# One fp32 injection of gate inputs per 16 steps, no staging in SBUF or by GpSimd, and output gates in a PSUM bank of their own

## The chip, the cores and the metric

One core of one Trainium2 chip. The metric is the device time of one execution in microseconds. TensorE is called PE, its weight loads PEld, VectorE DVE, ScalarE ACT, GpSimd POOL, and SyncE, which here only issues DMAs, SP.

## The reference, cut to what matters

Batch 2, sequence 1024, width 256. Two residual layers, one behind the other:

```python
# layer 0: LSTM over 1024 steps, H = 256
x_proj = x @ Wx + b
h_bar = x_proj[t] + prev_h @ Wh            # [2, 1024]: i, f, o, g
next_c = sigmoid(f) * prev_c + sigmoid(i) * tanh(g)
next_h = sigmoid(o) * tanh(next_c)
x = x + hs
# layer 1: causal attention, 16 heads of 16, one image key and value ahead of the 1024 word keys
qkv = x @ c_attn_w + c_attn_b
attn = softmax(q k^T / 4 + causal + mask)
x = x + (attn v) @ c_proj_w + c_proj_b
```

All in fp32. h0 and the image vector are the same input, `cond_1024` [2, 256].

## The kernel before, in words

The recurrence is a chain of 1024 steps, and the attention is laid into its gaps. The sequence is cut into 8 phases of 128 positions; a phase has 8 bodies of 16 steps. Body n of phase ph runs 16 recurrence steps (`st` 0 to 15) and, from phase 1, the attention of tile n (four heads of one batch row) for the 128 queries of the phase before. Each engine has its own instruction stream, written out by hand step by step; a semaphore per kind of event is the only order between them. After phase 7 the function `last_body` computes the attention of the last 128 queries, without recurrence.

One step, on the four 32-row groups of the PE array (`tile_position=(0, 32*j)`): the 1024 gate columns are split into two halves b of 128 columns for each group j, of which 96 are i, f and g (`IFG`) and 32 are o. Half b has the PSUM bank `gp[b]`, of which two rows per group are used.

- PE adds h (two columns, the batch, as the stationary operand) times `Wh` onto the gate inputs. `group` (L485) issues four products, one for each j; each fp32 product becomes two instructions. The order is: half 0 with h of half 0; the first 64 columns of half 1 with it; wait for h of half 1; half 0 with it (`g_ready[0]`); the other 64 columns of half 1 with h of half 0; half 1 with h of half 1 (`g_ready[1]`).
- DVE transposes i, f, g of half 0 (L1059), o of half 0 (`transpose_outs`, L1056), i, f, g of half 1 (L1062); computes the new c of half 0 (`new_c`, L1046, one multiply-and-reduce and one read of the accumulator per batch row), transposes o of half 1, computes the new c of half 1; and at the end h of each half (L1068).
- ACT computes the tanh of the gates (L885) and of o and c (L893), two instructions each.
- After the step's share of attention, PE waits for the output transposes (`t_done`) and *injects* the gate inputs of the next step: `inject` multiplies a 0/1 matrix `pick` (two columns) with 128 rows of gate inputs in bf16, 4 products for each half. It starts the accumulation in `gp[b]`.

The gate inputs x @ Wx + b come in chunks of 64 steps (128 rows of 1024), 16 in all. PE computes them in phase 0, one product of 256 columns a step (L629), DVE adds the bias into `xps` every second step (L1087), POOL splits each piece of 256 columns into three bf16 parts with four tensor_tensor instructions (`split`, L407 to L414), SP stores the parts in DRAM and later loads 8 steps of them at a time (`stage_gate_inputs`) into one of two buffers `xp_st`. SP also copies x for these products to a staging buffer.

The attention of a tile uses one bank, `misc`, for small products in a fixed order (`misc_use`), the banks `S[0..3]` for scores, and `PV` for the sums over V. K and V of all tiles lie in `kv_all`. For each tile SP copies its weights, x, K and V to the staging buffers `wst`, `x1st`, `kst`, `vst`; POOL rounds the old keys to fp32r in `k_r` (L435; L462 in the last part), copies the biases (`bst`, L439) and the image's key and value. In phases 1 to 4, PE issues a product of no use in some steps (`keep_warm`, L592). At steps 7 and 15 DVE adds h/2 to x (L1123). At step 9 PE transposes the maxima into `misc` and DVE makes `q_head` in four instructions (L1137).

Of the kernel before, what the change touches and what calls it, by code (L numbers as in the profile page):

```python
# [23 lines left out]
F32 = mybir.dt.float32  # L24
# [6 lines left out]
P = 128  # L31
# [12 lines left out]
ROWS = STEPS // 2 * BATCH  # L44
PARTS = 3
# [4 lines left out]
CHUNKS = SEQ // XCH  # L50
MASK_ROW, MAX_ROW = HDIM, HDIM + 1
# [8 lines left out]
def lstm_attention(nc, x_t, wx, wh, b_x, h0, w_qk, b_qk, w_v, b_v, w_p, b_p, w_uk, b_uk, w_uv, b_uv,  # L60
                   mask, ident_in, pick_in, sel_in, tri_in, tri_t_in, head_col, out):
    ctx = ExitStack()
    with ctx:
# [6 lines left out]
        def sem(name):  # L70
            return ctx.enter_context(nc.semaphore(name))


        xp_dram = nc.dram_tensor("gate_inputs", (SEQ * BATCH // ROWS, PARTS, ROWS, GATES * D), BF16,
                                 kind="Internal").ap()
# [3 lines left out]
        Wx = sb("Wx", [P, KT, GATES * D])  # L79
        Wh = sb("Wh", [P, KT, GATES * D])  # L80
        bx = sb("bx", [P, GATES * D])
# [7 lines left out]
        Buk = sb("Buk", [1, TILES, P])  # L89
        Buv = sb("Buv", [1, TILES, P])  # L90
# [10 lines left out]
        xp_st = [sb(f"xp_st{i}", [P, GATES * D], BF16) for i in range(2)]  # L101
        pick = sb("pick_rows", [P, ROWS], BF16)
        pickf = sb("pick_rows_f32", [P, ROWS])
        zero = sb("zero", [P, 1])
        x_st = sb("x_st", [P, 2, KT, XCH * BATCH])
# [8 lines left out]
        ring = sb("h2_ring", [P, STEPS, KT, BATCH])  # L114

        X1 = [sb(f"x1_{i}", [P, KT, BATCH, BLOCK]) for i in range(2)]
        xp_parts = sb("xp_parts", [P, PARTS, GATES * D], BF16)
# [6 lines left out]
        wst = sb("wst", [P, 2, KT, P])  # L124
        bst = sb("bst", [2, 2, P])
        x1st = sb("x1st", [P, KT, BLOCK])
        kst = sb("kst", [P, SEQ])
        vst = sb("vst", [P, PHASES, P])

        Wuk = kst[:, :].rearrange("p (k t m) -> p k t m", k=KT, t=TILES)  # L130
        Wuv = vst[:, :, :].rearrange("p (k t) m -> p k t m", k=KT)
        kimg_st = sb("kimg_st", [P, QUADS])
        vimg_st = sb("vimg_st", [QUADS, P])
        qT = sb("qT", [P, BLOCK])
        q_r = sb("q_rounded", [P, BLOCK], F32R)
        k_r = sb("k_rounded", [P, SEQ], F32R)
# [5 lines left out]
        xps = PT[:, 0, :, :].rearrange("p k q -> p (k q)")  # L142
# [8 lines left out]
        PV = bank("pv_ps")  # L151
        misc = bank("misc_ps")

        def sems(text):
            return [sem(name) for name in text.split()]

        loaded_first, loaded, ones_set, scaled, ready = sems("loaded_first loaded ones_set weights_scaled prologue_done")
        xp_mm, xp_add, img_mm, img_copied, img_made, masks_made = sems("xp_mm xp_add img_mm img_copied img_made masks_made")
        kst_half_in = [sem(f"kst_half_in{c}") for c in range(2)]
        xp_split, xp_out = sems("xp_split xp_out")  # L160
        x_in = [sem(f"x_in{u}") for u in range(2)]
        xp_in = [sem(f"gate_inputs_in{i}") for i in range(2)]
        x1_evac, wst_in, x1st_in, kst_in, vst_in, k_stored, out_stored = sems(
            "x1_evac wst_in x1st_in kst_in vst_in k_stored out_stored")
        last_scores, last_max, k_rounded, bst_ready, kimg_ready, vimg_ready, vimg_used = sems("last_scores last_max k_rounded bst_ready kimg_ready vimg_ready vimg_used")
# [3 lines left out]
        max0_done, max_done, mt_done, pv_ready, oT_ready, OT_ready = sems(  # L169
            "max0_done max_done mt_done pv_ready oT_ready OT_ready")  # L170
        g_ready, ifg_done, t_done, th_done, c_done, tc_done, h_done = [
            [sem(f"{name}{b}") for b in range(KT)]
            for name in ("g_ready", "ifg_done", "t_done", "th_done", "c_done", "tc_done", "h_done")]
# [5 lines left out]
        FIRST = [(Wx[:], wx), (xT[:, :, 0:FIRST_X, :], x_t[:, :, 0:FIRST_X, :]), (bx[:, :], b_x.partition_broadcast(P)),  # L179
                 (condT[:], h0), (pickf[:], pick_in), (Wh[:], wh)]  # L180
# [17 lines left out]
        def wait(eng, semaphore, count):  # L198

            if not (isinstance(count, int) and count <= 0):  # L200
                eng.wait_ge(semaphore, count)

        def misc_use(ph, n, new, old, name):


# [51 lines left out]
        def _(sp):  # L257
            for dst, source in FIRST:
                sp.dma_start(dst, source).then_inc(loaded_first, 16)
# [20 lines left out]
            for u in range(2):  # L280
                stage_x(u, 1 + u)
# [1004 lines left out]
```

## Time and profile before

| | us |
|---|---|
| median of 3 runs (lowest to highest) | 2598.97 (2596.06 to 2601.93) |
| profiled execution | 2603.3 |
| its span in the profile | 2601.5 |
| mean granted PE clock | 0.986 of full |

The span runs from the first to the last instruction of the core. In 40 slices of it, PE is busy for 70% and more in all but the first, DVE for 60 to 80% in all but the first and the last three. POOL is busy for 30 to 50% in the first six slices and hardly afterwards. The chain of work that ended last lies for 67% on PE and for 27% on DVE. The largest groups of instructions are the Wh products (L485, 1112.9 us of PE), the multiplies of `new_c` (548.2 us of DVE), the tanh of the gates (436.0 us of ACT) and the scores (L526, 356.0 us of PE). DMAs move 110.99 MB.

### The profile page before, as it was taken

What the parts mean: (1) busy time and instruction counts of PE and PEld (TensorE: products, weight loads), DVE (VectorE), ACT (ScalarE), POOL (GpSimd) and SP (SyncE); (2) the same over time, 40 slices, a digit from 0 to 9 for tenths busy, and PEclk for the clock granted to TensorE, in tenths of its full rate; (3) what the DMA queues carried; (4) which work ended last, traced back from release to release, by engine and by line L of the source; (5) the groups of instructions that cost most, each with busy time, mean ns of one, the idle gap of its engine ahead of it and who ended that gap; (6) DMA issues with size and microseconds to landing.
All of it is one profiled execution on the core that took longest, in us unless ns stands there. A gap on an engine that the chain in (4) does not pass through costs nothing.

```text
span 2601.5 us, 138937 instructions
## 1 busy us (share of the span) xinstructions
PE 2367.6 (91%) x57464; PEld 1700.0 (65%) x57464; DVE 1941.0 (75%) x15710; ACT 1109.4 (43%) x4931; POOL 289.2 (11%) x527
## 2 busy tenths in 40 slices
PE   4878889999999999999999999999999999999898
PEld 2444466666666666666676666766776777777666
DVE  4777767777777777777777778887788778777443
ACT  1333334444444444444444444444544454454232
POOL 3455430000000000000000000000000000000110
PEclk8999989999999999999999999999999999998899
DMA  4211110000100010110111111111111111111111
GB/s 154 62 51 50 53 53 21 26 24 24 34 30 26 29 33 28 34 34 31 37 36 33 38 40 37 34 42 38 44 39 44 39 47 40 45 46 35 61 70 59
DMA packets 79209, 110.99 MB, mean 43 GB/s; under 512 B 8718, under 2 KB 45966, under 8 KB 78195
## 3 DMA queue, kind: packets, MB, share of 16 engines
q1 hardware_dynamic: 78580, 102.11, 11.7%
q8 instruction: 455, 7.45, 1.2%
q14 instruction: 174, 1.43, 0.2%
HBM read 21.07 MB, written 15.47 MB: 14 GB/s over the span
## 4 chain that ended last, share of the span: by engine, by line
PE 67%; DVE 27%; issue 4%; ACT 2%; DMA 1%; POOL 0%; SPq 0%; DVEq 0%; POOLq 0%
PE gates_ps L485 35%; PE scores_ps L526 12%; DVE products L1046 6%; DVE gates_t L1059 4%; DVE state L1056 4%; DVE gates_t L1062 4%; PE scores_ps L514 2%; DVE q_head L1137 2%; PE misc_ps L643 2%; DVE mx L1035 2%; DVE h_ring L1068 2%; ACT tanh_oc L893 2%; PE misc_ps L644 1%; PE misc_ps L661 1%; PE misc_ps L704 1%
## 5 line engine op out<-in xcount | busy, mean ns | idle before, releaser
L485 PE MATMUL gates_ps<-Wh,h_ring 128*2 128x128 f32 (+1 forms) x40960 | 1112.9, 252 | 35.9 <-DVE h_ring L1068 31.4
L885 ACT ACTIVATE state<-gates_t 128x6 f32<-128x6 f32 x2048 | 436.0, 213 | 1132.4 <-DVE gates_t L1059 1018.9
L485 PEld LDWEIGHTS gates_ps<-Wh,h_ring 128*2 128x2 f32 x40960 | 772.7, 84 | 164.4 <-DVE h_ring L1068 68.0
L1046 DVE CUSTOM_DVE_ANT_1 products<-state 128x4 f32<-128x4 f32 x4096 | 548.2, 171 | 3.2
L1059 DVE STREAM_TRANSPOSE gates_t<-gates_ps 128x96 f32<-128x96 f32 x1024 | 288.4, 282 | 342.5 <-PE gates_ps L485 326.0
L893 ACT ACTIVATE tanh_oc<-state 128x4 f32<-128x4 f32 x2048 | 421.2, 206 | 174.6 <-DVE state L1046 57.5
L1068 DVE SCALAR_TENSOR_TENSOR h_ring<-tanh_oc 128x2 f32<-128x2 f32 x2048 | 364.4, 178 | 164.6 <-ACT tanh_oc L893 146.1
L485 PE MATMUL gates_ps<-xp_st,pick_rows 128*2 128x128 bf16 x8200 | 294.7, 218 | 139.5 <-DVE state L1056 108.4
L1056 DVE STREAM_TRANSPOSE state<-gates_ps 128x32 f32<-128x32 f32 x2048 | 392.9, 192 | 0.0
L526 PE MATMUL scores_ps<-q_head,kst 128*128 128x128 f32 x2304 | 356.0, 291 | 19.6 <-DVE q_head L1137 18.2
L526 PEld LDWEIGHTS scores_ps<-q_head,kst 128*128 128x128 f32 x2304 | 290.0, 192 | 97.3 <-issue 58.6
L1046 DVE DVE_READ_ACCUMULATOR2_ANT state<- 128x1 f32 x4096 | 336.2, 82 | 0.0
L485 PEld LDWEIGHTS gates_ps<-xp_st,pick_rows 128*2 128x2 bf16 x8200 | 124.7, 79 | 316.7 <-issue 253.5
L1062 DVE STREAM_TRANSPOSE gates_t<-gates_ps 128x96 f32<-128x96 f32 x1024 | 283.2, 277 | 3.5 <-PE gates_ps L485 3.5
L1035 DVE TENSOR_REDUCE mx<-scores_ps 128x1 f32<-128x512 f32 (+3 forms) x320 | 161.5, 523 | 0.0
L876 ACT ACTIVATE PT<-scores_ps 128x512 f32<-128x512 f32 (+3 forms) x320 | 146.6, 458 | 5.4 <-PE scores_ps L529 3.8
L447 POOL COPY kimg_st<-KIMG 128x4 f32<-128x4 f32 x56 | 10.4, 185 | 991.8 <-PE misc_ps L536 991.8
L514 PE MATMUL scores_ps<-k_rounded,q_rounded 32*128 32x512 f32 (+3 forms) x320 | 116.6, 430 | 0.3 <-POOL k_rounded L435 0.3
L629 PE MATMUL scores_ps<-Wx,x_st 128*128 128x256 f32 x256 | 90.0, 433 | 0.0
L542 PE MATMUL pv_ps<-PT,vst 128*32 128x128 f32 x2304 | 89.6, 279 | 0.3 <-issue 0.3
L643 PE MATMUL misc_ps<-x,wst 128*128 128x128 f32 x448 | 79.7, 300 | 0.0
L643 PEld LDWEIGHTS misc_ps<-x,wst 128*128 128x128 f32 x448 | 58.4, 190 | 25.0 <-issue 25.0
(143 smaller groups left out, 1892.8 us busy)
## 6 DMA issues: line engine op xcount, KB each, us to landing
wst<-Wqk SPq DMA_DIRECT2D x65, 256.0 KB, 2.4
gate_inputs<-xp_parts SPq DMA_DIRECT2D x51, 256.0 KB
xp_st<-gate_inputs SPq DMA_DIRECT2D x130, 96.0 KB, 2.0
x1st<-x SPq DMA_DIRECT2D x64, 128.0 KB, 2.2
kst<-kv_all SPq DMA_DIRECT2D x24, 256.0 KB, 2.3
vst<-kv_all SPq DMA_DIRECT2D x8, 512.0 KB, 2.9
kv_all<-kst SPq DMA_DIRECT2D x56, 64.0 KB, 1.8
vst<-kv_all SPq DMA_DIRECT2D x8, 448.0 KB, 3.1
```

Source lines behind the costliest of these rows:

```text
L485: last = mm(gp[b][LANES * j:LANES * j + BATCH, lo:hi], lhsT, rhs[:, at + lo:at + hi], start=start, stop=stop, skip_group_check=True, tile_ ...
L514: last = mm(bank[:, 0:nb * BLOCK], q_r[quad(j), :], k_r[quad(j), c * BLOCK:(c + nb) * BLOCK], start=True, stop=c + nb < total, skip_group_ ...
L526: last = mm(o, kst[:, kb * BLOCK:(kb + 1) * BLOCK], q_head[:, j, :], start=True, stop=kb != total - 1, skip_group_check=True)
L643: mm(misc[:, 0:BLOCK], wst[:, which, k, :], X1[cur][:, k, n // TILES, :], start=k == 0, stop=False)
L885: nc.scalar.activation(gates[:, b, :, 0:O_AT].rearrange("p r g -> p g r"), Tsb[b][:, :].rearrange("p (g r) -> p g r", g=O_AT)[:, :, 0:BATC ...
L893: nc.scalar.activation(TOC[b][:, :, :], oc[:, :, b, 0:BATCH], ACT.Tanh).then_inc(tc_done[b], 1)
L1035: return v.reduce_max(mx[:, j, at:at + 1], S[j][:, 0:min(CHUNK, B - c) * BLOCK], AX)
L1046: last = v.tensor_tensor_reduce(out=products[b][:, r, :].rearrange("p (a k) -> p a k", a=2), in0=state[:, now, at:at + 8].rearrange("p (a ...
L1056: v.transpose(state[:, nxt, at:at + LANES], gp[b][:, IFG:HALF]).then_inc(t_done[b], 1)
L1059: v.transpose(Tsb[0][:, :], gp[0][:, 0:IFG]).then_inc(ifg_done[0], 1)
L1062: v.transpose(Tsb[1][:, :], gp[1][:, 0:IFG]).then_inc(ifg_done[1], 1)
L1068: v.scalar_tensor_tensor(ring[:, st, b, :], TOC[b][:, 0, :], 1.0, TOC[b][:, 1, :], ALU.add, ALU.mult).then_inc(h_done[b], 1)
```

## The change

1. *Injection.* The gate inputs stay fp32. `inject` writes those of 16 steps at once: `pick` now has 32 columns, so the two rows of each step lie in their own PSUM rows, 32 per group. It is issued once a body, after step 15. The contraction is over the 32 rows of the body (`tile_position=(32*i, 32*j)`).
2. *Recurrence products.* Since row pair st of the banks belongs to step st, the stationary operand of step st is h of steps 0 to st of the body, 2(st+1) columns; the rows before st collect sums that nothing reads again. `ring` now holds h with steps side by side, two bodies in turn. ACT and DVE read the columns 2 st and 2 st + 1 of the transposed tiles; c is kept in the same way.
3. *Output gates.* They leave `gp[0]` and `gp[1]` for a bank `gp_o` (in the place of `PV`). The order on PE is: i, f, g of both halves with h of half 0; wait; i, f, g of half 0, then of half 1 with h of half 1; then the output gates of both halves, with h of half 0 and of half 1. DVE transposes half 0, half 1, then both halves' output gates in one instruction, then computes c of half 0 and 1.
4. *No staging.* PE, ACT and DVE read `kv_all`, `KIMG`, `VIMG`, `Wqk`, `Bqk`, x and `X1` where they lie. `k_r` holds the rounded keys of all eight tiles, written once by ACT. POOL keeps one memset. SP stores a chunk of gate inputs as fp32 and loads it whole, 64 steps at a time; chunk 0 stays in SBUF. `Wx`, `bx` and the image weights lie in parts of `kv_all` that are not yet used.
5. *Banks.* The sums over V go to `misc`; the maxima are transposed into `S[0]`; the products of `keep_warm` go to `S` banks.
6. *Start.* The first loads have two semaphores: DVE waits for Wx, x, bx, h0 and pick before it scales Wx, and for Wh later. Memsets come first, three casts move to step 0 of body 4.

```diff
-        def group(b, lhsT, rhs, start, stop, lo=0, hi=HALF):
+        def group(b, st, lhsT, rhs, start, stop, first_row=0):
                 for j in range(QUADS):
                     at = j * D + b * HALF
-                    last = mm(gp[b][LANES * j:LANES * j + BATCH, lo:hi], lhsT, rhs[:, at + lo:at + hi],
-                              start=start, stop=stop, skip_group_check=True, tile_position=(0, LANES * j))
+                    last = mm(gp[b][LANES * j:LANES * j + BATCH * (st + 1), 0:IFG], lhsT, rhs[:, at:at + IFG],
+                              start=start, stop=stop, skip_group_check=True, tile_position=(first_row, LANES * j))
                 return last
-            def inject(step):
-                half, k = divmod(step, STEPS // 2)
+            def output_gates(st, lhsT, rhs, start, stop, first_row=0):
+                gates = rhs.rearrange("p (j b c) -> p j b c", j=QUADS, b=KT)
+                for j in range(QUADS):
+                    o = gp_o[LANES * j:LANES * j + BATCH * (st + 1), 0:KT * LANES].rearrange("r (b c) -> r b c", b=KT)
+                    last = mm(o, lhsT, gates[:, j, :, IFG:HALF], start=start, stop=stop, skip_group_check=True,
+                              tile_position=(first_row, LANES * j))
+                return last
+            def inject(g):
+                chunk, i = divmod(g, CHUNK_GROUPS)
+                rows = slice(ROWS * i, ROWS * (i + 1))
                 for b in range(KT):
-                    group(b, pick[:, BATCH * k:BATCH * k + BATCH], xp_st[half], True, False)
+                    group(b, STEPS - 1, pick[rows, :], xp_st[chunk % 2][rows, :], True, False, ROWS * i)
+                output_gates(STEPS - 1, pick[rows, :], xp_st[chunk % 2][rows, :], True, False, ROWS * i)
...
-                        h = [ring[:, (st - 1) % STEPS, k, :] for k in range(KT)]
+                        h = [ring[:, n % 2, k, 0:st + 1, :].rearrange("p t b -> p (t b)") for k in range(KT)]
                         pe.wait_ge(h_done[0], t + st + 1)
-                        group(0, h[0], Wh[:, 0], False, False)
-                        group(1, h[0], Wh[:, 0], False, False, 0, HALF // 2)
+                        group(0, st, h[0], Wh[:, 0], False, False)
+                        group(1, st, h[0], Wh[:, 0], False, False)
                         pe.wait_ge(h_done[1], t + st + 1)
-                        group(0, h[1], Wh[:, 1], False, True).then_inc(g_ready[0], 1)
-                        group(1, h[0], Wh[:, 0], False, False, HALF // 2, HALF)
-                        group(1, h[1], Wh[:, 1], False, True).then_inc(g_ready[1], 1)
+                        group(0, st, h[1], Wh[:, 1], False, True).then_inc(g_ready[0], 1)
+                        group(1, st, h[1], Wh[:, 1], False, True).then_inc(g_ready[1], 1)
+                        output_gates(st, h[0], Wh[:, 0], False, False)
+                        output_gates(st, h[1], Wh[:, 1], False, True).then_inc(o_ready, 1)
...
-                    if lstm:
-                        nxt = (st + 1) % STEPS
-                        if nxt == 0:
-                            pe.wait_ge(xp_in[0], 16 * (BODIES * ph + n + 2))
-                        if nxt == STEPS // 2:
-                            pe.wait_ge(xp_in[1], 16 * (BODIES * ph + n + 1))
-                        for b in range(KT):
-                            pe.wait_ge(t_done[b], t + st + 1)
-                        inject(nxt)
+                    if lstm and st == STEPS - 1 and BODIES * ph + n + 1 < BODIES * PHASES:
+                        chunk, group_in_chunk = divmod(BODIES * ph + n + 1, CHUNK_GROUPS)
+                        if chunk and not group_in_chunk:
+                            pe.wait_ge(xp_in[chunk % 2], 16 * ((chunk + 1) // 2))
+                        for b in range(KT):
+                            pe.wait_ge(ifg_done[b], t + st + 1)
+                        pe.wait_ge(o_done, t + st + 1)
+                        inject(BODIES * ph + n + 1)
...
-                        dve.wait_ge(g_ready[0], t + st + 1)
-                        v.transpose(Tsb[0][:, :], gp[0][:, 0:IFG]).then_inc(ifg_done[0], 1)
-                        transpose_outs(0)
-                        dve.wait_ge(g_ready[1], t + st + 1)
-                        v.transpose(Tsb[1][:, :], gp[1][:, 0:IFG]).then_inc(ifg_done[1], 1)
-                        new_c(0)
-                        transpose_outs(1)
-                        new_c(1)
+                        for b in range(KT):
+                            dve.wait_ge(g_ready[b], t + st + 1)
+                            v.transpose(Tsb[b][:, :], gp[b][:, 0:IFG]).then_inc(ifg_done[b], 1)
+                        dve.wait_ge(o_ready, t + st + 1)
+                        v.transpose(state[:, nxt, OUTS_AT:CELL_AT], gp_o[:, 0:KT * LANES]).then_inc(o_done, 1)
+                        new_c(0)
+                        new_c(1)
...
-                        nc.scalar.activation(k_r[:, (B - 1) * BLOCK:B * BLOCK], misc[:, 0:BLOCK], ACT.Copy)
-                        nc.scalar.activation(kst[:, (B - 1) * BLOCK:B * BLOCK], misc[:, 0:BLOCK],
+                        nc.scalar.activation(k_r[:, n, (B - 1) * BLOCK:B * BLOCK], misc[:, 0:BLOCK], ACT.Copy)
+                        nc.scalar.activation(kv_all[:, n, (B - 1) * BLOCK:B * BLOCK], misc[:, 0:BLOCK],
                                              ACT.Copy).then_inc(misc_free, 1)
...
-                    bank = S[0] if st in (8, 9) else PV
+                    bank = S[{8: 1, 9: 1, 10: 1, 11: 2, 12: 3}.get(st, 0)]
```

## Rows read from the trace of the kernel before

**Rows 1.** The page: busy time, share of the span, instructions of each engine.
```profile
PE 2367.6 (91%) x57464; PEld 1700.0 (65%) x57464; DVE 1941.0 (75%) x15710; ACT 1109.4 (43%) x4931; POOL 289.2 (11%) x527
```

**Rows 2.** Stretches: length, busy time (instructions) by engine, clock, DMA share, GB/s.
```profile
39.44:364.47 325.03, 260.71 (x6416) 150.94 (x6404) 255.95 (x1889) 106.50 (x512) 160.72 (x253) 1.00 0.17 50
364.47:2408.93 2044.46, 1932.04 (x49513) 1416.45 (x49502) 1602.10 (x13640) 947.11 (x4288) 95.23 (x220) 0.99 0.11 35
2408.93:2601.50 192.57, 167.55 (x1511) 126.92 (x1499) 73.38 (x157) 54.28 (x129) 20.17 (x32) 0.93 0.18 64
```

**Rows 3.** Timeline of one step of phase 0: start, duration, engine, line, what.
```profile
209.56 0.28 DVE L1059 STREAM_TRANSPOSE gates_t<-gates_ps 128x96 f32<-128x96 f32 x1 [0.52 <-PE gates_ps L485]
209.75 0.30 PEld L629 LDWEIGHTS scores_ps<-Wx,x_st 128*128 128x128 f32 x2 [0.22 <-issue]
209.77 0.17 DVE L1056 STREAM_TRANSPOSE state<-gates_ps 128x32 f32<-128x32 f32 x1
209.89 0.28 DVE L1062 STREAM_TRANSPOSE gates_t<-gates_ps 128x96 f32<-128x96 f32 x1
210.12 0.16 DVE L1046 CUSTOM_DVE_ANT_1 products<-state 128x4 f32<-128x4 f32 x1
210.46 0.17 DVE L1046 CUSTOM_DVE_ANT_1 products<-state 128x4 f32<-128x4 f32 x1
210.65 0.16 DVE L1068 SCALAR_TENSOR_TENSOR h_ring<-tanh_oc 128x2 f32<-128x2 f32 x1
210.87 1.06 PE L485 MATMUL gates_ps<-Wh,h_ring 128*2 128x128 f32 x40
210.99 0.16 DVE L1068 SCALAR_TENSOR_TENSOR h_ring<-tanh_oc 128x2 f32<-128x2 f32 x1 [0.17 <-ACT tanh_oc L893]
211.67 0.28 DVE L1059 STREAM_TRANSPOSE gates_t<-gates_ps 128x96 f32<-128x96 f32 x1 [0.18 <-PE gates_ps L485]
```

**Rows 4.** Timeline around 1285.2, phase 4: h of half 0, injection, Wh products.
```profile
1285.19 0.16 DVE L1068 SCALAR_TENSOR_TENSOR h_ring<-tanh_oc 128x2 f32<-128x2 f32 x1
1285.42 0.28 PE L485 MATMUL gates_ps<-xp_st,pick_rows 128*2 128x128 bf16 x8
1285.54 1.05 PE L485 MATMUL gates_ps<-Wh,h_ring 128*2 128x128 f32 x40
```

**Rows 5.** Timeline around 212.7, phase 0: POOL and DVE.
```profile
212.66 0.67 POOL L410 TENSOR_TENSOR PT<-PT,xp_parts 128x256 f32<-128x256 f32 x1
212.75 0.59 DVE L1046 CUSTOM_DVE_ANT_1 products<-state 128x4 f32<-128x4 f32 x1
```

**Rows 6.** Timeline of the start, DVE.
```profile
12.45 1.03 DVE L992 TENSOR_SCALAR Wx<-Wx 128x1024 f32<-128x1024 f32 x2 [12.45 <-DMA Wh<-wh]
20.24 1.49 DVE L1004 TENSOR_SCALAR Wh<-Wh 128x1024 f32<-128x1024 f32 x2
39.44 0.28 DVE L1059 STREAM_TRANSPOSE gates_t<-gates_ps 128x96 f32<-128x96 f32 x1 [12.28 <-PE gates_ps L485]
```

**Rows 7.** Groups on POOL: busy us, mean ns, idle before by releaser.
```profile
L435 POOL TENSOR_TENSOR k_rounded<-kst,zero 128x128 fp32r<-128x128 f32 (+5 forms) x48 | 44.8, 934 | 260.1 <-DMA kst<-kv_all 260.1
L439 POOL COPY bst<-Bqk 2x256 f32<-2x256 f32 x56 | 21.8, 389 | 211.6 <-PE misc_ps L644 211.6
```

**Rows 8.** PE after a wait at 2337.6, and two stretches at a lower clock.
```profile
2337.64 0.29 PE L485 MATMUL gates_ps<-Wh,h_ring 128*2 128x128 f32 x4 [0.91 <-DVE h_ring L1068]
...
366.50:380.10 13.60, 13.55 (x128) 11.73 (x132) 2.04 (x18) 1.17 (x6) 0.79 (x2) 0.50 0.25 69
2339.40:2356.40 17.00, 17.00 (x258) 10.89 (x254) 10.34 (x68) 3.42 (x18) 0.28 (x1) 0.50 0.03 8
```

**Rows 9.** Lines 485 and 542, weight loads: duration ns min/median/max.
```profile
L485 PEld LDWEIGHTS gates_ps<-Wh,h_ring x40960: 80/85/129, 38.0 to 2408.8; 128*2 128x2 f32 x200
...
L542 PEld LDWEIGHTS pv_ps<-PT,vst x2304: 106/110/178, 427.1 to 2594.9; 128*32 128x32 f32 x192
```

**Rows 10.** The chain near the end: start, share of the chain, what.
```profile
2593.43 1.93 PE pv_ps L542 x64
```

More of the change, by code:

```diff
@@ L150, in lstm_attention @@
         S = [bank(f"scores_ps{j}") for j in range(QUADS)]
-        PV = bank("pv_ps")
+        gp_o = bank("gates_o_ps")
         misc = bank("misc_ps")
@@ L201, in wait, with stores @@
                 eng.wait_ge(semaphore, count)
+        def stores(chunk):
+            return (chunk + CHUNK - 1) // CHUNK
         def misc_use(ph, n, new, old, name):
             first = not inner(n)
-            names = (["q", "k", "img1", "v"] + ["init"] * first + ["max"]) * new + ["sel", "proj"] * old + ["img2"] * new
-            before = 8 * tiles_before(ph, n) + (ph - 1) + inner(n) - 2 * (not (ph == 1 and first))
+            names = (["q", "k", "img1", "v"] + ["init"] * first) * new + ["pv", "sel", "proj"] * old + ["img2"] * new
+            before = 8 * tiles_before(ph, n) + (ph - 1) + inner(n) - 3 * (not (ph == 1 and first))
             return before + names.index(name)
@@ L339, in body @@
-                if lstm:
-                    sp.wait_ge(g_ready[1], t + STEPS)
-                    stage_gate_inputs(1, group + 1)
-                if ph == 0:
-                    sp.wait_ge(xp_mm, PIECES * (2 * n + 3))
-                    stage_x(1, next_chunk[1])
-                    store_gate_inputs(chunk[1], 2 * n + 3)
+                if ph == 0:
+                    for chunk in (2 * n + 1, 2 * n + 2):
+                        if chunk < CHUNKS:
+                            store_gate_inputs(chunk)
+                    if n == 0:
+                        stage_gate_inputs(1)
@@ L348, in body @@
+                if lstm:
+                    chunk, group = divmod(BODIES * ph + n, CHUNK_GROUPS)
+                    if group == CHUNK_GROUPS - 1 and chunk + 2 < CHUNKS:
+                        sp.wait_ge(g_ready[1], t + 1)
+                        stage_gate_inputs(chunk + 2)
                 if old and not inner(n):
@@ L921, in body @@
                     if st == 9 and old:
-                        act.wait_ge(pv_ready, T)
-                        nc.scalar.activation(oT[:, :], PV[:, 0:BLOCK], ACT.Copy).then_inc(oT_ready, 1)
+                        act.wait_ge(misc_ready, misc_use(ph, n, new, old, "pv") + 1)
+                        nc.scalar.activation(oT[:, :], misc[:, 0:BLOCK], ACT.Copy).then_inc(misc_free, 1)
+                    if ph == 1 and not inner(n) and st == 10:
+                        for i in range(CHUNK):
+                            act.wait_ge(xp_out[i], 16 * stores(CHUNKS - CHUNK + i))
                     if st in (10, 11, 12, 13) and new:
@@ L1133, in body @@
                     if st == 9 and new:
-                        dve.wait_ge(misc_ready, misc_use(ph, n, new, old, "max") + 1)
+                        dve.wait_ge(max_ready, T + 1)
                         for j in range(QUADS):
                             rows = slice(LANES * j, LANES * (j + 1))
-                            last = v.tensor_tensor(q_head[rows, j, :], qT[rows, :], misc[rows, 0:BLOCK], ALU.add)
-                        last.then_inc(misc_free, 1)
+                            last = v.tensor_tensor(q_head[rows, j, :], qT[rows, :], S[0][rows, 0:BLOCK], ALU.add)
+                        last.then_inc(q_ready, 1)
                     if st == 10 and old:
```

437 lines of the change are left out of this document (140 added, 297 removed).

## The prediction

> **What bounds the kernel now.** The first part of the page gives PE 91% of the span, more than any other engine [rows 1], but a busy share does not say what a step waits for. So I split the span at the starts of L1059, the first transpose of each recurrence step [rows 2]. Phase 0 has 128 steps in 325 us, 2.54 us each, and this is the phase in which POOL is busy for 160.7 us. Phases 1 to 7 run from 364.47 to 2408.93, the start of the last step: 895 periods in 2044.5 us, 2.28 each. The attention of the last block takes the last 192.6 us. Only the 1024 steps are worth a close look.
>
> A step in which nothing is late lasts 2.11 us [rows 3]: transpose at 209.56, the next at 211.67. Counted from the transpose T0: the second (T1) starts at +0.33, when PE has delivered half 1; new_c(0) at +0.56, new_c(1) at +0.90; h of half 0 is done at +1.25, h of half 1 at +1.59; Wh products start at +1.31 (0.06 after h0). Two arms meet in PE: h0's products fill it until h1 arrives. Counted from the starts of L1059, of the 895 periods of phases 1 to 7, 322 are 2.13 us or less and 573 are longer; in phase 0, 57 and 71. The longer ones are of two kinds. In one, PE is late: in [rows 4] h0 is done at 1285.35 and Wh products begin at 1285.54, as scores and then the injection came first. In the other, DVE is held: in [rows 5] a 0.16 us multiply takes 0.59 us, beginning just after a POOL tensor_tensor that lasts 0.67.
>
> **The change, part by part.** Durations are of the profiled execution, 2603.3 us with a span of 2601.5; the runs shown have a median of 2598.97, 4.3 less, and I carry the difference over.
>
> *Start.* DVE waits until 12.45 for Wh, the last of the first loads; its bias adds make way for the scaling of Wh at 20.24, and the first step's transpose comes at 39.44 [rows 6]. In between lie POOL's splits, the store and the reload, which go: chunk 0 stays in SBUF. What remains after 20.24 is the scaling, 1.49 for two instructions and half as much for the third, and a first set of products, 0.79 and its wake: 23.4. DVE no longer waits for Wh before it scales Wx; I take 2 for that (bounds 0 and 4: Wh is one of two 1 MB loads that share 12.4 us): 21.4. Gain 18.
>
> *POOL in phase 0.* The splits go. The 128 steps lose what they have above 2.105: 325.0 − 128 × 2.105 = 55.6. DVE's 64 bias adds remain, in its gap between h1 (211.15) and the next transpose (211.67) [rows 3].
>
> *POOL later.* The rounding of old keys (48 instructions, mean 0.93 us) and the bias copy (56 of 0.39) go [rows 7]. Summed over the multiply and h instructions that they stretch beyond their usual length, DVE loses some 19 us to the first and 9 to the second; I take 26. The loads of K, V, X1 and weights by SP go with them; no step waits for them beyond the first, so 0 (bound: 4). Also one stretch at half clock, 17 us at 0.50 granted; the 16 steps that hold most of it take 45.1 us, the 16 before them 37.8; it begins within 2 us of a gap of 0.91 in which PE waits for an h that the rounding holds [rows 8]. Gain 7.
>
> *Order of gates, in steps where nothing is late.* Forty Wh instructions take 1.06 us, the last 0.27 [rows 3]: 0.79 for 3,584 columns, 0.22 ns each. After: h0's 16 instructions of 96 columns are 1,536 columns, as many as before (0.34). h1 to half 0's end: 768 instead of 1,024, −0.056. Half 1 follows 0.17 after, instead of 0.34; output gates (1,024 columns) 0.225 after that. On DVE a 96-wide transpose takes 0.28 and lets the next start at 0.21, a 32-wide takes 0.17, so about 0.10; I put the 64-wide at 0.155 (bounds 0.10 and 0.21). So T1 starts at +0.21; the output transpose at +0.42 (its data at +0.40); new_c(0) at +0.575, 0.01 later than now; new_c(1) at +0.775, 0.12 earlier. h0 is done at 1.26, h1 at 1.465. But h1's products wait for h0's, which now start at 1.32 and end at 1.66. The gain of 0.12 is thus not cashed; the step gets 0.035 shorter, only by the 0.056 less what h0 loses. About 450 steps (322, 57, and most of phase 0's held ones): 16 us.
>
> *Weights of up to 32 columns.* The stationary operand has 2(st+1) columns instead of 2. A 32-column load takes 110 ns against 85 [rows 9], 0.8 ns a column; after an idle PE 12 ns in the mean, counted above. In a stream: 64 products with 32-column weights take 1.93 us [rows 10], (1.93 − 0.27) / 7,680 columns = 0.22 ns each, the same as with 2 columns. So the load is hidden, 0. The Trainium skill ("TensorE: Matmul & The Clock Gate", LDWEIGHTS) gives columns / 1.2 ns, 25 ns for 30 columns; the trace agrees. Its part "The mechanism" says that a load overlaps running products only when the row group differs; here all share it. By that the six sets of four between h0 and half 0 would each show its load, the rival of wide loads below; [rows 10] speak against it.
>
> *PE-late and DVE-late steps.* The per-step injection is 8 instructions, 0.12 between their start and that of Wh's [rows 4], of which I take 0.11. It lies between attention and Wh, so a PE-late step loses 0.11 until it meets the floor. Where DVE is late (maxima and q_head after h1), h1 comes 0.12 earlier. 573 steps by 0.105, some being only 0.05 above the floor: 60.
>
> *The new injection.* 24 fp32 instructions, 2,048 columns, once per 16 steps: 0.45, and a drain of about 0.1 (weight loads stand 0.22 at a change of tiles [rows 3]). In phase 0 it fits into PE's idle time. In phases 1 to 4 it overruns by some 0.2 a body, in 5 by 0.3, in 6 and 7 by 0.5: 8 × (4 × 0.2 + 0.3 + 2 × 0.5) = 17.
>
> *Elsewhere.* The last 8 steps of phase 0 lose their gate-input products as well as the injection, with Wh products 0.79 of 2.07 us and the image products behind; there the clock already falls (0.50 granted [rows 8]). It may fall earlier: 5 lost. At the end DVE's last multiply is held 1.7 by rounding: 1.6 gained. The misc bank takes V's sums, free by step 7: 0. The 16-step rows of h cost one more small DVE instruction a body, hidden. Three casts move into a step once: below 1.
>
> Sum: −18 − 55.6 − 26 − 7 − 16 − 60 + 17 + 5 − 1.6 = −162.2. Span 2439, time **2437 us**.
>
> **Rivals.** *The clock falls in steps without attention* (slower, if often). The injection leaves, keep-warm products stay, and PE has less to do in steps 0, 1, 14, 15 of phases 1 to 4. A 17 us stretch costs 7, as above. For it: it fell after a gap of 0.91 us on PE [rows 8]. Against it: in phase 0 PE is busy for 260.7 of 325 us only, held steps and all, and the clock holds 1.00 [rows 2]. Eight stretches: 2437 + 56 = 2493. At 23 (162 / 7) it eats all; one in each of the 32 bodies of phases 1 to 4 gives 2437 + 224 = 2661. *Loads of wide weights show*: on average 15 columns more than now, 0.83 ns each [rows 9], before each of six sets of four: 12.5 ns × 6 × 1024 = 77, 2514. It would need [rows 10] not to hold for loads behind 64- and 96-column products. *The output transpose delays new_c(0)*: DVE waits for all three banks before it. Margin 0.02; if its data come 0.07 later, h0 and every step is late by 0.05: 2437 + 51 = 2488. *Phase 0's holds stay*, their cause being the bias adds: 2437 + 56 = 2493. Against: the held instructions begin beside POOL's [rows 5]. *The floor falls further* (h1's arm decides, 0.1 instead of 0.035): 450 × 0.065 = 29 less, 2408.
>
> **Numbers.** Chances: my sum 0.66; falls further 0.08; output transpose 0.07; wide loads 0.06; clock a few times 0.06, often 0.03; holds stay 0.04. The predicted time is the first. Range 2390 to 2510: it leaves out wide loads, the clock often, and the edges of the rest, under 0.2. A change of 0.2% (5 us) is what can be told from none here. Faster 0.95, same 0.01, slower 0.04; slower is the clock, with a little for what I overlook.
>
> **What would show it.** The first step's transpose near 21.4 us; phase 0 about 266 us; undisturbed steps 2.07 with T1 at +0.21 and new_c(0) at +0.57; no multiply over 0.2 us; in PE-late steps Wh products directly behind attention; POOL near 2 us; granted clock 0.98 or more in every phase. A floor above 2.11 would make the costing of the new order of gates wrong, a granted clock of 0.9 in phases 1 to 4 the whole forecast.

## The result and the profile after

| | before | changed |
|---|---|---|
| median of the four runs taken together (lowest to highest) | 2600.45 (2596.06 to 2604.23) | 2451.10 (2444.64 to 2458.78) |
| again, in a later set of runs (15 and 4) | 2601.38 | 2448.15 (2441.27 to 2452.42) |
| profiled execution, span | 2603.3, 2601.5 | 2444.64, 2442.5 |

The changed kernel takes 0.9427 of the time of before, 95% interval [0.9395, 0.9459]; in the second set 0.9409 [0.9392, 0.9426]. The forecast was 2437, range 2390 to 2510.

The page's first part, to be read against [rows 1]: POOL is busy for 2.0 us instead of 289.2, DVE for 180 us less, PE for 152 less although it has 1,500 more instructions.

```profile
PE 2215.4 (91%) x58976; PEld 1769.0 (72%) x58976; DVE 1761.1 (72%) x14744; ACT 1043.1 (43%) x4931; POOL 2.0 (0%) x5
```

The stretches of [rows 2], cut at the same events (first transpose of phase 0, of phase 1, of the last step, end); columns as there:

```profile
20.52:286.66 266.14, 218.71 (x6591) 156.30 (x6584) 191.71 (x1767) 96.12 (x512) 0.00 (x0) 0.99 0.12 45
286.66:2248.87 1962.21, 1820.84 (x50836) 1478.87 (x50829) 1490.61 (x12800) 890.90 (x4288) 0.00 (x0) 1.00 0.03 8
2248.87:2442.50 193.63, 168.95 (x1513) 128.36 (x1503) 71.89 (x157) 54.58 (x129) 0.00 (x0) 0.92 0.01 4
```

Against before: start 18.9 us shorter, phase 0 58.9, phases 1 to 7 82.3, the end 1.1 longer. This execution was the fastest of its four; I call it the first profile below. The later set's profiled one (2452.42, span 2450.3) gives 18.5, 54.1, 79.8 and −1.1, and stands nearer to the medians; I call it the control.

The step that answers to [rows 3], DVE's timeline in phase 0:

```profile
200.67 0.45 DVE L877 STREAM_TRANSPOSE gates_t<-gates_ps 128x96 f32<-128x96 f32 x2 [0.65 <-PE gates_ps L311]
201.05 0.25 DVE L879 STREAM_TRANSPOSE state<-gates_o_ps 128x64 f32<-128x64 f32 x1
201.23 0.16 DVE L867 CUSTOM_DVE_ANT_1 products<-state 128x4 f32<-128x4 f32 x1
...
201.76 0.33 DVE L885 SCALAR_TENSOR_TENSOR h_ring<-tanh_oc 128x2 f32<-128x2 f32 x2
```

Two transposes stand in the first row, and the second starts 0.21 after the first. The outputs follow at +0.38, the first multiply at +0.56, h of half 0 is done at +1.25 and h of half 1 at +1.42, and the next transpose comes at 202.73, 2.06 later. Of the 895 periods of phases 1 to 7, 601 are now 2.13 us or less (mean 2.07), against 322 (mean 2.105).

Where the change put its own work, step 15 of a body of phase 3:

```profile
944.62 0.49 PE L427 MATMUL scores_ps<-tri,ident 128*128 128x128 f32 x2
...
945.04 0.53 PE L311 MATMUL gates_ps<-xp_st,pick_rows 32*32 32x96 f32 x16
945.05 0.33 DVE L885 SCALAR_TENSOR_TENSOR h_ring<-tanh_oc 128x2 f32<-128x2 f32 x2
...
945.40 0.29 PE L320 MATMUL gates_o_ps<-xp_st,pick_rows 32*32 32x64 f32 x8
...
945.62 0.84 PE L311 MATMUL gates_ps<-Wh,h_ring 128*2 128x96 f32 x32
...
946.36 0.45 DVE L877 STREAM_TRANSPOSE gates_t<-gates_ps 128x96 f32<-128x96 f32 x2 [0.55 <-PE gates_ps L311]
```

h of half 0 is done at 945.21, but keep-warm (L427) and the injection run before Wh can start at 945.62. The step lasts 2.40 us.

### The profile page after: what moved, and what is told of

Same layout as the page of the kernel before. It is cut to its first block, busy times and chain, and to the rows that moved or that the text cites. A ratio compares the mean times of both kernels' runs of the same rounds, so it can differ in the third digit from the quotient of the medians.

```text
span 2442.5 us, 138255 instructions
## 1 busy us (share of the span) xinstructions
PE 2215.4 (91%) x58976; PEld 1769.0 (72%) x58976; DVE 1761.1 (72%) x14744; ACT 1043.1 (43%) x4931; POOL 2.0 (0%) x5
## 4 chain that ended last, share of the span: by engine, by line
PE 62%; DVE 29%; ACT 5%; issue 3%; DMA 0%; SPq 0%
PE gates_ps L311 29%; DVE gates_t L877 10%; PE scores_ps L361 9%; ACT tanh_oc L715 5%; DVE h_ring L885 5%; PE gates_o_ps L320 4%; DVE state L879 4%; DVE products L867 4%; PE misc_ps L479 3%; DVE q_head L967 2%; PE scores_ps L349 2%; PE misc_ps L480 2%; DVE mx L855 2%; PE misc_ps L495 1%; PE misc_ps L496 1%
## 5 line engine op out<-in xcount | busy, mean ns | idle before, releaser
L311 PE MATMUL gates_ps<-Wh,h_ring 128*2 128x96 f32 (+1 forms) x32768 | 877.5, 248 | 179.5 <-DVE h_ring L885 170.0
L311 PEld LDWEIGHTS gates_ps<-Wh,h_ring 128*2 128x2 f32 (+1 forms) x32768 | 645.7, 97 | 369.8 <-DVE h_ring L885 320.8
L877 DVE STREAM_TRANSPOSE gates_t<-gates_ps 128x96 f32<-128x96 f32 x2048 | 459.4, 262 | 421.3 <-PE gates_ps L311 412.9
L867 DVE CUSTOM_DVE_ANT_1 products<-state 128x4 f32<-128x4 f32 x4096 | 424.0, 159 | 1.8
L320 PE MATMUL gates_o_ps<-Wh,h_ring 128*2 128x64 f32 (+3 forms) x16384 | 417.3, 219 | 0.0
L361 PE MATMUL scores_ps<-q_head,kv_all 128*128 128x128 f32 x2304 | 357.6, 292 | 10.8 <-DVE q_head L967 9.5
L361 PEld LDWEIGHTS scores_ps<-q_head,kv_all 128*128 128x128 f32 x2304 | 291.6, 193 | 55.5 <-DVE q_head L967 19.0
L320 PEld LDWEIGHTS gates_o_ps<-Wh,h_ring 128*2 128x2 f32 (+3 forms) x16384 | 320.1, 98 | 0.0
L879 DVE STREAM_TRANSPOSE state<-gates_o_ps 128x64 f32<-128x64 f32 x1024 | 250.9, 245 | 0.4
L427 PE MATMUL scores_ps<-tri,ident 128*128 128x128 f32 x448 | 101.6, 309 | 0.0
L427 PEld LDWEIGHTS scores_ps<-tri,ident 128*128 128x128 f32 x448 | 71.7, 194 | 21.4 <-issue 10.5
```

Source lines behind the costliest of these rows:

```text
L311: last = mm(gp[b][LANES * j:LANES * j + BATCH * (st + 1), 0:IFG], lhsT, rhs[:, at:at + IFG], start=start, stop=stop, skip_group_check=True ...
L320: last = mm(o, lhsT, gates[:, j, :, IFG:HALF], start=start, stop=stop, skip_group_check=True, tile_position=(first_row, LANES * j))
L361: last = mm(o, kv_all[:, tile, kb * BLOCK:(kb + 1) * BLOCK], q_head[:, j, :], start=True, stop=kb != total - 1, skip_group_check=True)
L427: mm(bank[:, P:2 * P], ident[:, :], tri[:, :], start=True, stop=True, skip_group_check=True)
L867: last = v.tensor_tensor_reduce(out=products[b][:, r, :].rearrange("p (a k) -> p a k", a=2), in0=state[:, now, at:at + 8].rearrange("p (a ...
L877: v.transpose(Tsb[b][:, :], gp[b][:, 0:IFG]).then_inc(ifg_done[b], 1)
```

## The experiments

Differences in time are taken between ratios, against the changed kernel at 0.9409, 0.001 being 2.6 us. The 95% intervals of the ratios are worth 3 to 8 us to either side, so a difference below 6 to 8 us is not told from none by the times alone. Step times, from the one profiled execution of each kernel, are medians over the eight bodies of a phase, counted from the starts of the first transpose; they repeat within 0.01 to 0.02 us in steps that an edit does not touch.

### What GpSimd had cost in phase 0

```diff
+            for piece in range(PIECES, PIECES * CHUNKS):
+                pool.wait_ge(xp_add, piece + 1)
+                for i in range(4):
+                    nc.gpsimd.tensor_tensor(pp[:, :], px[:, :], pz[:, :].to_broadcast([P, PIECE]), ALU.add).then_inc(px_done, 1)
+                    pool.wait_ge(px_done, 4 * (piece - PIECES) + i + 3)
```

> The changed kernel with four GpSimd additions of 128x256 fp32 to bf16 on scratch tiles behind each of the 60 later gate-input pieces of phase 0 (the split's work that the change took out), and nothing read from them. Theory, GpSimd's work held VectorE's recurrent instructions: phase 0 gets longer by 45 to 60 us (before less after was 58.9), later phases stay as they are: about 2505 us. Rival, the time went with the stores and additions of the three parts: phase 0 within 5 us of 266, 2451 us.

Measured: 2505.65 us, ratio 0.9633 [0.9619, 0.9647], 58 us more. The stretches of phase 0 and of phases 1 to 7:

```profile
20.43:345.36 324.93, 232.61 (x6591) 156.43 (x6584) 253.16 (x1767) 98.55 (x512) 146.84 (x240) 0.98 0.10 37
345.36:2308.06 1962.70, 1820.83 (x50836) 1478.86 (x50829) 1490.45 (x12799) 890.73 (x4288) 0.00 (x0) 1.00 0.03 8
```

Phase 0 is back at before's 325.0, without a split, a bf16 product or a reload of parts in it, and phases 1 to 7 are the changed kernel's. One step:

```profile
232.89 2.68 POOL L311 TENSOR_TENSOR pool_parts<-pool_x,pool_zero 128x256 bf16<-128x256 f32 x4 [2.40 <-DVE PT L916]
...
233.43 0.25 DVE L890 STREAM_TRANSPOSE state<-gates_o_ps 128x64 f32<-128x64 f32 x1
...
233.61 0.60 DVE L878 CUSTOM_DVE_ANT_1 products<-state 128x4 f32<-128x4 f32 x1
```

The multiply takes 0.60 instead of 0.16 and ends at 234.21; POOL's second addition ends at about 234.23 (2.68 / 4 = 0.67 each). The transpose, which reads PSUM, keeps its 0.25.

The same with `nc.gpsimd.memset(px[:, :], 0.0)` in place of each addition:

> As the run with GpSimd's additions, with four fp32 memsets of 128x256 in place of the four additions: GpSimd writes and reads nothing. Theory, VectorE is held by whatever GpSimd does in SBUF: phase 0 gets longer in proportion to GpSimd's busy time. Rival, only instructions that read two operands hold it: phase 0 within 5 us of 266, 2451 us.

Measured: 2449.50, ratio 0.9415 [0.9384, 0.9446]: nothing. Theory fell, the rival holds: phase 0 takes 268.2 us, between the two profiles of the changed kernel (266.1 and 270.9), where holds in proportion to POOL's busy time (74.9 us instead of 146.8) would have added 28 to 30. In the row below POOL does three memsets in a row across a multiply, which keeps its time:

```profile
194.79 1.05 POOL L310 MEMSET pool_x<- 128x256 f32 x3
...
195.16 0.17 DVE L877 CUSTOM_DVE_ANT_1 products<-state 128x4 f32<-128x4 f32 x1
```

In this run 223 multiplies of phase 0 begin while a memset runs, and none takes more than 0.17 us; in the run with additions 180 begin beside an addition, and their median is 0.59.

So it is not POOL's being busy, and what the memsets lack is the reading. The Trainium skill ("SBUF — State Buffer", "SBUF: two separate sides") says so: a VectorE instruction with two SBUF inputs and a GpSimd one that reads SBUF exclude each other for a whole instruction, and one that only writes does not. Both runs agree.

### What GpSimd had cost later

```diff
+                    pool.wait_ge(h_done[1], t + (2 if ph < 5 else 4))
+                    nc.gpsimd.tensor_tensor(qr[:, 0:keys], qf[:, 0:keys], qz[:, :].to_broadcast([P, keys]), ALU.add).then_inc(qx_done, 1)
+                pool.wait_ge(misc_ready, misc_use(ph, n, new, old, "k") + 1)
+                nc.gpsimd.tensor_copy(qb[:], Bqk[:, (n + 1) % TILES]).then_inc(qx_done, 1)
```

> The changed kernel with the GpSimd work of phases 1 to 7 put back on scratch tiles: a rounding of all earlier keys (128x128 to 128x768 fp32) in steps 0 to 3 of each body from phase 2 on, and the 2x256 copy behind the key projection. The prediction counted 26 us for the two; what is left of the gain of phases 1 to 7 when the runs on order and injection are taken off it is 82 - 52 - 33 + 21 = 18 us. Theory, holds of VectorE: the step behind each rounding gets longer by the hold, the step with the copy (2.08 now, 2.30 before) by 0.2: +18 to +35 us. Rival, no holds in these phases: within 3 us of the control.

Measured: 2452.95, ratio 0.9438 [0.9421, 0.9455], 7.5 more, between theory and rival; but phases 1 to 7 are only 2.3 more than in the control (1966.98 against 1964.70). My theory fell. The copy, with h of both halves before it:

```profile
1198.75 0.33 DVE L911 SCALAR_TENSOR_TENSOR h_ring<-tanh_oc 128x2 f32<-128x2 f32 x2
1198.96 0.61 PEld L337 LDWEIGHTS gates_ps<-Wh,h_ring 128*10 128x10 f32 x32
1198.96 0.85 PE L337 MATMUL gates_ps<-Wh,h_ring 128*10 128x96 f32 x32
...
1199.10 0.39 POOL L324 COPY pool_b<-Bqk 2x256 f32<-2x256 f32 x1 [5.22 <-PE misc_ps L506]
```

h1 (h of half 1) ends at 1199.08, and the copy fits into DVE's gap behind it. In the last run below, which has the old order as well, h1 is 0.16 later and the same copy meets it, in 55 of the 56 bodies:

```profile
1288.92 0.39 POOL L332 COPY pool_b<-Bqk 2x256 f32<-2x256 f32 x1 [5.20 <-PE misc_ps L512]
1288.97 0.36 DVE L930 SCALAR_TENSOR_TENSOR h_ring<-tanh_oc 128x2 f32<-128x2 f32 x1 [0.17 <-ACT tanh_oc L754]
```

That step then lasts 2.31, against 2.11 in the run with the old order alone and 2.15 in the one with the extra products alone (both below). The copy reads one operand, so one is enough to hold DVE. The rounding was tied here to the end of an h1 and so lay in the gap as well; only where it outlasts the gap does it show (1.25 us: the next step 2.11, 1.47 us: 2.32). Before, it began wherever its load landed, often in the middle of a step, and there it did hold h. In the kernel before, step 2 of a body of phase 6:

```profile
1882.42 1.25 POOL L435 TENSOR_TENSOR k_rounded<-kst,zero 128x640 fp32r<-128x640 f32 x1 [6.89 <-DMA kst<-kv_all]
1882.44 1.24 DVE L1068 SCALAR_TENSOR_TENSOR h_ring<-tanh_oc 128x2 f32<-128x2 f32 x1 [0.17 <-ACT tanh_oc L893]
```

An h of 0.16 us takes 1.24, and the step lasts 3.18. So this run says nothing on what the rounding cost before; the last run does, by comparison.

### The injection of every step

```diff
+                    if lstm:
+                        for b in range(KT):
+                            pe.wait_ge(ifg_done[b], t + st + 1)
+                            for j in range(QUADS):
+                                mm(gp[b][LANES * j:LANES * j + BATCH, 2 * P:3 * P], extra[:, 0:BATCH], extra[:, :],
+                                   start=True, stop=True, skip_group_check=True, tile_position=(0, LANES * j))
```

> The changed kernel with eight bf16 products of 128 columns (two stationary columns) put behind every step's other work on TensorE, into spare columns of the gate banks: the per-step injection that the change took out, in size and number. Theory, it costs only where TensorE is late, some 0.11 us a step, and the steps of phases 1 to 7 with TensorE late are 275 now and a little more with it: +30 to +40 us, 2485. Rival, as the prediction counted it (all 573 steps late on TensorE or VectorE): +60 us or more, 2513. Rival, it hides: within 5 us.

The extra products start sums of their own in the gate banks, which alters the gates' values. Measured: 2489.17, ratio 0.9569 [0.9553, 0.9585], 42 more. The same step 11 of phase 4, in the changed kernel:

```profile
1212.57 0.22 PE L364 MATMUL scores_ps<-tri_th,identh 128*128 128x128 bf16 x1
...
1212.72 0.86 PE L311 MATMUL gates_ps<-Wh,h_ring 128*26 128x96 f32 x32
```

and with the extra products:

```profile
1231.24 0.22 PE L365 MATMUL scores_ps<-tri_th,identh 128*128 128x128 bf16 x1
...
1231.39 0.28 PE L553 MATMUL gates_ps<-extra 128*2 128x128 bf16 x8
...
1231.50 0.83 PE L312 MATMUL gates_ps<-Wh,h_ring 128*26 128x96 f32 x32
```

Wh starts 0.26 behind the start of the last score product instead of 0.15, and the step lasts 2.24 instead of 2.16. Phases 1 to 7 grow by 42.7 (2007.39), against the 30 to 40 of theory. Steps in which PE had slack of 0.1 or more don't change; steps 2, 3 and 5 had less and join the late ones (2.06 to 2.15). Step 15 is 0.22 longer in all 56 bodies, 12 us, which before didn't have, as it had no second injection there. That leaves 30 us for what the change took out.

### The order of the gates

```diff
-                        group(1, st, h[0], Wh[:, 0], False, False)
+                        group(1, st, h[0], Wh[:, 0], False, False, 0, 0, HALF // 2)
                         pe.wait_ge(h_done[1], t + st + 1)
                         group(0, st, h[1], Wh[:, 1], False, True).then_inc(g_ready[0], 1)
+                        group(1, st, h[0], Wh[:, 0], False, False, 0, HALF // 2, HALF)
                         group(1, st, h[1], Wh[:, 1], False, True).then_inc(g_ready[1], 1)
-                        output_gates(st, h[0], Wh[:, 0], False, False)
-                        output_gates(st, h[1], Wh[:, 1], False, True).then_inc(o_ready, 1)
```

(and on DVE the two transposes of 32 in their old places)

> The changed kernel with the order and the banks of the gates of before: output gates in the banks of their halves, half 1's products with h0 divided in two, each half's outputs transposed by themselves; the one injection per 16 steps stays. Theory, the order is worth the 0.045 us by which the undisturbed step fell and some 0.1 in steps that wait for VectorE: 0.045 x 480 + 0.1 x 139 = 36 us, 2487. Rival, the arm through h0 sets the step anyway: 0 to 10 us, 2456. Rival, the order is the main gain in the late steps too: +0.1 x 895 = 90 us, 2541.

Measured: 2505.64, ratio 0.9634 [0.962, 0.9649], 58 more, of which 50 in phases 1 to 7 (2014.65, a few of them from a longer stretch at half clock at their start). The undisturbed step is 2.11 at the start of a body and 2.13 at its end, against 2.05 and 2.08; h1 is done at +1.58 against +1.42. Step 9, in which DVE is late with the maxima behind h1, is 2.70 against 2.53 in every body of phases 1 to 5; step 7 of phases 4 to 7 is 0.10 to 0.17 longer. Steps in which PE is late, such as 13 of phase 4, are 2.16 in both. The order is worth more than I had given it, and where I had said: on the floor and where DVE is late.

### The wide weights

```diff
-                        h = [ring[:, n % 2, k, 0:st + 1, :].rearrange("p t b -> p (t b)") for k in range(KT)]
+                        h = [ring[:, n % 2, k, st:st + 1, :].rearrange("p t b -> p (t b)") for k in range(KT)]
```

> The changed kernel with a stationary operand of two columns in every recurrent product (the last step's h alone) in place of two to 32; left out is the placing of the sums in the rows of their step, so the values are not the reference's. Theory, wide loads lie beside the products and show by 0.025 us between step 0 and 15 and by about 0.02 where TensorE is late: -5 to -15 us, 2440. Rival, the loads' full width shows in every product: -77 us, 2374.

Measured: 2441.97, ratio 0.9385 [0.9369, 0.9402], 6 less; phases 1 to 7 take 1957.7, 7 less than in the control. The undisturbed step is 2.05 throughout a body instead of rising to 2.08. Behind 96- and 64-column products the width of a 32-column load is hidden but for 0.03 us a step, although all these loads are on the same rows of the array. The rule quoted in the prediction, by which each load would show (77 us), does not hold for them.

### What is left of the new injection

Over all 128 rows:

```diff
-                rows = slice(ROWS * i, ROWS * (i + 1))
+                cols = slice(ROWS * i, ROWS * (i + 1))
                 for b in range(KT):
-                    group(b, STEPS - 1, pick[rows, :], xp_st[chunk % 2][rows, :], True, False, ROWS * i)
+                    group(b, STEPS - 1, pick[:, cols], xp_st[chunk % 2], True, False)
```

> The changed kernel with an injection that contracts over all 128 rows of the staged chunk (a 128-row selection matrix of 32 columns with ones in the 32 rows of its group), so that its products have the row tile of the recurrent ones. Theory, the change of row tile costs TensorE a drain into and out of the injection, some 0.1 us a body where TensorE is late: -3 to -8 us, 2445. Rival, no drain is at stake and 128 rows cost as 32: 0.

Measured: 2438.90, ratio 0.9370 [0.9345, 0.9394], 10 less. The same place in a body as above:

```profile
947.93 0.54 PE L311 MATMUL gates_ps<-xp_st,pick_rows 128*32 128x96 f32 x16
...
948.40 0.84 PE L311 MATMUL gates_ps<-Wh,h_ring 128*2 128x96 f32 x32
```

Injection to Wh is 0.47 instead of 0.58, with four times the rows in each product. Step 15 falls from 2.40 to 2.30 in phases 1 to 4, and by as much in 5 to 7. Over 56 bodies this is 6 us (phases 1 to 7 take 7 less than in the control); the rest of the 10 is within the noise. The Trainium skill ("TensorEngine Tiling (Array Packing)", "Key Properties") says that a change of tiling mode drains TensorE; the trace agrees on the way out of the injection, where it cost 0.10 to 0.11 us. The way in is the same in both kernels, 0.42 from the start of the keep-warm product, whose tile differs from that of either injection.

Without keep-warm in step 15:

```diff
-                    return int(st in (0, 1, 8, 9, 14, 15) or (B == 1 and st in (10, 11, 12, 13)))
+                    return int(st in (0, 1, 8, 9, 14) or (B == 1 and st in (10, 11, 12, 13)))
```

> The changed kernel without the clock-keeping product in step 15 of a body (phases 1 to 4 have it), which lies ahead of the injection. Theory, step 15 is late on TensorE and gets shorter by the product's 0.22 us: -0.22 x 32 = -7 us, 2444. Rival, the step waits for VectorE's read of the gate banks and not for TensorE: 0. Rival, the clock falls: each half-clock stretch of 13.7 us adds about 7 us.

Measured: 2437.38, ratio 0.9368 [0.9343, 0.9393], 11 less; step 15 is 2.10 instead of 2.40 in phases 1 to 4 (0.30 x 32 = 10 us, more than the product's 0.22 each), the others are as they were, and the granted clock is 1.00 in these phases after the first 17 us. The run with memsets, which left the changed kernel's time as it was, was made beside these two and has 0.9415: against it they gain 12.

Without any (`return 0`):

> The changed kernel without any clock-keeping products (steps 0, 1, 8, 9, 14, 15, and 10 to 13 with one past block). Theory, the clock holds without them and step 15 gains: -7 us, 2444. Rival, the granted clock falls to half in phases 1 to 3, where attention is short: 7 us more for each stretch, 10 of them 2521.

Measured: 2460.42, ratio 0.9441 [0.941, 0.9472], 19 more than without the one product. Two adjacent stretches in phase 4:

```profile
1316.10:1329.70 13.60, 11.23 (x366) 9.30 (x368) 9.61 (x90) 6.80 (x30) 0.00 (x0) 1.00 0.02 4
1329.70:1343.30 13.60, 13.60 (x202) 10.72 (x190) 6.34 (x53) 4.06 (x20) 0.00 (x0) 0.50 0.01 1
```

PE was busy for 11.2 of 13.6 us before the grant fell to 1.2 GHz; that body takes 40.5 us instead of 34.5. Four stretches of 3.4 us came before it, in phases 1 to 3. This is the profiled execution, 2449.42, 11 below the median; the four slower ones have a mean clock of 0.974 to 0.978 against 0.983. So the clock rival of the prediction is real where these products are missing, and is held off by those that stayed.

The control, and both edits that gained:

> The changed kernel itself, as the measure for the runs beside it on the same chip: 2445 to 2459 us, as in its first four runs.

> The changed kernel with the injection over all 128 rows and without the clock-keeping product in step 15. In the two runs with one edit each, step 15 of phases 1 to 4 fell from 2.40 to 2.30 and to 2.10 us, against 2.08 in step 14. Theory, both in series on TensorE ahead of the next step's products: step 15 falls to about 2.08 in phases 1 to 4 (2.10 less what of the drain still shows) and by 0.10 in phases 5 to 7: 0.32 x 32 + 0.10 x 24 = 13 us less than the control beside it, about 2438. Rival, one edit's slack covers the other's: 8 us less.

Measured: control 2448.15, ratio 0.9409 [0.9392, 0.9426]; both edits 2436.03 (2428.57 to 2439.54), ratio 0.9365 [0.935, 0.9379], 11 less. Step 15 is 2.05 in phases 1 to 4, and 2.35, 2.58 and 2.80 in 5 to 7 (2.46, 2.68, 2.91 before these edits). In phases 1 to 4 the Wh products of step 0 start 0.06 behind h of half 0 again, so nothing is late there any more. By the steps the two gains add, 0.35 x 32 + 0.10 x 24 = 14 us. By the times it can't be told: 0.9365 is no different from 0.9370 and 0.9368 of the two alone. This version is 6.35% below before.

### All four put back

GpSimd's work of phase 0 and later, the products of every step and the old order, in one kernel; the gates' values are altered as in the run with the extra products.

> The changed kernel with all four put back at once: GpSimd's work of phase 0 and of the later phases, the eight bf16 products a step, the old order and banks of the gates. Still of the change are the start and the one injection per 16 steps. Theory, the terms add: 2451 + 54 + 38 + 54 + 18 = 2615 us (before 2600: it has no late start, some 19 us less, and both kinds of injection, 22 + 12 more). Rival, they overlap, since a step that waits for VectorE hides what TensorE has to do and the reverse: 2590 or less.

Measured: 2597.77, ratio 0.9976 [0.9963, 0.9988]. The four alone add up to 58 + 7.5 + 42 + 58 = 166 us; together they are 0.0567, 147 us. Neither end of what I had written holds exactly: they overlap by some 18 us. That the time is close to that of before is in part chance: the late start is missing (19 us less), and step 15 has both injections (32 us more). The old order makes the copy's hold visible, which works the other way, so what overlaps elsewhere is a little more. Phase 0 shows some of it: 322.6 us, no longer than with GpSimd's additions alone, where the old order alone adds 8 to the control's.

## Why the prediction held, point by point

*Start.* First transpose at 20.52, predicted 21.4: right.

*Phase 0.* 266.1 and 270.9 in the two profiles; predicted 265, or 270 if the 5 for the clock all fall into it. The first experiment shows the cause: POOL's additions alone bring back all of it. The rival "the holds come from the bias adds" is out, since these are still there.

*The clock at the end of phase 0.* In the kernels with the new code 10 to 41 us at half clock lie around the border of phases 0 and 1 (37.5 in the control, half of it on either side; 13.7 and 3.4 in the first profile), against 13.6 [rows 8]. Phases 0 and 1 together take 556.8 us in the control and 549.8 in the first profile, which is most of the 7.8 us between their spans. The 5 were about right. Of the runs without a profile only the mean clock is on record; among the first four it is 0.990 in the fastest and 0.983 in the slowest, so such stretches are the likely cause of the spread, which is not shown.

*Phases 1 to 7.* Predicted 87.5 less, or 82.5 if the 5 for the clock are counted here and not in phase 0; measured 82.3 and 79.8. The sum came out closer than its terms, which erred both ways; that part is luck:

| phases 1 to 7, us | predicted | measured |
|---|---|---|
| order of gates, and per-step injection | 11 + 60 = 71 | 50 + 30 = 80 |
| new injection | −17 | −23 |
| GpSimd later, with the clock stretch | 33 | 25, a remainder; some 31 by rows |

The first row is predicted as 11 of the 16 for the floor and 573 steps by 0.105. The injection was in truth worth less, 0.10 in those steps alone in which PE is late; the order was worth more. Its step of the prediction had the floor fall by 0.035 to 2.07 everywhere. It falls to 2.05 and climbs to 2.08 with the weights' width (narrow weights: 2.05 throughout). So two small errors met: 0.02 too little for the order, nothing for the loads. h of half 1 is done at +1.42, where I had 1.465.

The new injection is the term that was mis-sized. Step 15 stands 0.33 above the floor in phases 1 to 4, where I had 0.2; in 5, 6 and 7 I estimate 0.40, 0.57 and 0.58 more than without it (measured step 15 less that of before, from which 0.11 for the old injection is taken in 6 and 7 and the floor is put in 5), where I had 0.3, 0.5 and 0.5: 32 × 0.33 + 8 × 1.55 = 23. What I had left out in phases 1 to 4 is that a keep-warm product stands ahead of the injection in the same step: without it the step is 2.10.

GpSimd's later work is 82.3 − 80 + 23 = 25, by what is left; but this adds up single terms that were seen to overlap. The kernel with all four put back has the order of before and is the better measure. It takes 2053.8 us for these phases, 9 more than before. 32 more are the doubled step 15 and 6 its higher floor, so before had some 29 that it has not: about 15 in steps 0 to 3, where before rounds (step 2 is 2.85 and 3.09 in phases 5 and 6, against 2.16), 7 in the 16 steps with the stretch at half clock, and 7 that I do not assign; the loads by SP, put at 0, could be among these. The copy is in both kernels and holds h in both: step 3 is 2.30 and 2.31, some 0.16 above the 2.15 of the run with the extra products alone, 9 us over 56 bodies. Together 15 + 9 + 7 = 31, against 26 + 7 predicted. The copy alone was 9 of the 26; that holds only with the old order.

*The end.* 1.1 longer where I had 1.6 shorter; it was not followed up.

*The rivals.* The clock in steps without attention: no stretch in phases 1 to 7 after the first 19 us in either profile of the changed kernel, and it comes back when keep-warm goes. Wide loads: 6 us, not 77. Output transpose: new_c(0) at +0.56, no delay. The floor fell by 0.03 to 0.055, not by the 0.1 of an h1 that decides alone.

The forecast of 2437 is 14 and 11 us below the two medians. The control's span, 2450.3, is 11 above the forecast span of 2439: 9 in phases 0 to 7 (in the first profile, with less time at half clock, 1.4) and 3 at the end, less 0.4 at the start.

## What to carry to other kernels

Here GpSimd's additions and copies, which read SBUF, held VectorE's multiplies and h, and its memsets, which only write, did not: ask what a GpSimd instruction reads and at which point of the step it lands before counting it, as an earlier h hid the same copy that had cost 0.16 to 0.20 us a body. When work is gathered from every step into one, look at what else stands in that step; here a product that kept the clock up was nearly half of the new overrun. It could go there; with all of them gone the clock fell. Changes on different engines that shorten the same step can be added roughly (166 for 147), but not exactly; and a remainder, got by taking single terms off a total, carries that overlap.

## What the runs showed of the hardware that was not expected

- 240 memsets of 128x256 on GpSimd (0.31 us each) cost VectorE nothing, 240 additions of the same size (0.61 us each) cost 54 to 59 us.
- A product over 128 rows is no slower than one over 32: 16 instructions of 96 columns took 0.54 and 0.53 us, and the change of row tile that the small one needs cost 0.11 us, all of it behind the injection.
- The width of a weight load of up to 32 columns is hidden behind products of 96 and 64 columns on the same rows of the array: 6 us in 1024 steps of 48 loads each.
